# Counting edges for pairs of nodes: one 98-column matmul over 128 edges a pair, and one-hots compared in interleaved blocks of 16 pairs

**Profiler page.** The page is one execution under the profiler, slowest core; times in us unless marked ns, Lnnn a source line. Parts: engine busy times, 40 slices in busy tenths (PEclk is TensorE's granted clock), DMA queues, the critical chain, the costliest instruction groups (busy, mean ns, idle before and its releaser), DMA issues. The chain is left out here.

```text
span 3201.8 us, 56468 instructions
## 1 busy us (share of the span) xinstructions
PE 2775.3 (87%) x16803; PEld 2220.9 (69%) x16804; DVE 1736.5 (54%) x5215; ACT 866.4 (27%) x1733; POOL 571.9 (18%) x497
## 2 busy tenths in 40 slices
PE   2786899999999999998999998698888855999987
PEld 1454788888888888887999997355555533555554
DVE  5434988888898989871111111466666542333332
ACT  1332333333333333330000000122222122444443
POOL 3544000000000000000000000102222232555554
PEclk9898999999999999998999999699888877999999
DMA  4331111111111111112232322702211201333333
GB/s 132 104 93 31 40 59 46 58 48 57 50 55 57 49 58 46 58 48 89 94 102 97 101 98 72 246 23 59 56 58 46 77 28 28 57 54 54 56 53 45
DMA packets 168895, 214.99 MB, mean 67 GB/s; under 512 B 31558, under 2 KB 146382, under 8 KB 168344
## 3 DMA queue, kind: packets, MB, share of 16 engines
q1 hardware_dynamic: 140068, 176.12, 16.8%
q0 software_dynamic: 28784, 38.36, 6.5%
HBM read 119.81 MB, written 94.62 MB: 67 GB/s over the span
## 5 line engine op out<-in xcount | busy, mean ns | idle before, releaser
L808 PE MATMUL ph<-yh,counts 128*128 128x258 f16 x2401 | 569.4, 274 | 31.5 <-issue 30.3
L912 DVE TENSOR_SCALAR hot_key<-iota_key,key 128x392 f16<-128x392 f16 x2352 | 566.7, 320 | 50.4 <-PE pc L798 44.5
L809 PE MATMUL pl<-yl,counts 128*128 128x256 f16 x2401 | 567.4, 273 | 0.0
L861 ACT ACTIVATE counts<-pc 128x392 fp8e4<-128x392 f32 x784 | 389.8, 497 | 607.2 <-PE pc L798 602.4
L798 PE MATMUL pc<-hot_key,hot_lo 128*128 128x392 f16 x2352 | 521.2, 331 | 20.6 <-DVE hot_key L912 14.8
L1046 PE MATMUL h_ph<-y2h,whole 128*128 128x256 f16 x2401 | 525.7, 273 | 7.5 <-DMA whole<-adj 7.5
L1047 PE MATMUL h_pl<-y2l,whole 128*128 128x256 f16 x2401 | 525.6, 273 | 0.0
L808 PEld LDWEIGHTS ph<-yh,counts 128*128 128x128 fp8e4 x2401 | 349.7, 146 | 60.9 <-issue 46.8
L798 PEld LDWEIGHTS pc<-hot_key,hot_lo 128*128 128x128 f16 x2352 | 316.1, 147 | 80.8 <-DVE hot_key L912 32.9
L809 PEld LDWEIGHTS pl<-yl,counts 128*128 128x128 fp8e4 x2401 | 351.0, 146 | 14.9 <-issue 0.3
L1046 PEld LDWEIGHTS h_ph<-y2h,whole 128*128 128x128 fp8e4 x2401 | 349.4, 146 | 7.9 <-issue 7.5
(11 more groups left out here) (286 smaller groups left out, 3461.4 us busy)
## 6 DMA issues: line engine op xcount, KB each, us to landing
adj<-counts SPq DMA_DIRECT2D x49, 784.0 KB, 3.3
whole<-adj SPq DMA_DIRECT2D x49, 784.0 KB, 4.7
we<-in_ffn_W SPq DMA_DIRECT2D x16, 512.0 KB
xb<-in_x SPq DMA_DIRECT2D x7, 896.0 KB, 5.9
acc<-xr SPq DMA_DIRECT2D x7, 896.0 KB
xnt<-xnt_sb SPq DMA_DIRECT2D x14, 448.0 KB, 4.1
xt<-xnt SPq DMA_DIRECT2D x49, 128.0 KB, 2.0
acc_in<-acc SPq DMA_DIRECT2D x49, 128.0 KB, 2.0
```

The lines of the kernel that those rows point to most:

```text
L808: nc.tensor.matmul(ph[:, 0:D + 2], counts[b][:, :, hi], yh[:, hi, :], start=(hi == 0), stop=(hi == TILES - 1))
L809: last = nc.tensor.matmul(pl[:, 0:D], counts[b][:, :, hi], yl[:, hi, :], start=(hi == 0), stop=(hi == TILES - 1))
L861: nc.scalar.activation(counts[b][:, g * GN:(g + 1) * GN, :].rearrange("p n h -> p (n h)"), pc[g % BANKS][:, 0:GC], ACT.Copy, scale=1.0 / C ...
L912: last = nc.vector.tensor_scalar(hot_key[:, g % ONEHOTS, c, :], iota_key[:], key[:, g, c:c + 1], None, ALU.is_equal)
```

**Starting point.**

| what | value |
|---|---|
| time, median of 3 runs | 3204.03 us (3202.16 to 3204.82) |
| profiled execution: time, span | 3203.4 us, 3201.8 us |
| TensorE matmul busy | 2775.3 us (87%) |
| TensorE weight load busy | 2220.9 us (69%) |
| VectorE busy | 1736.5 us (54%) |
| ScalarE busy | 866.4 us (27%) |
| GpSimd busy | 571.9 us (18%) |
| counting matmuls | 2352, 331 ns each on record |
| key one-hots on VectorE | 2352, 320 ns each on record |

**Task.**

```python
def _mean_aggregate(x, src, tgt, num_nodes):
    summed = jax.ops.segment_sum(x[src], tgt, num_segments=num_nodes)
    count = jax.ops.segment_sum(jnp.ones((src.shape[0],), x.dtype), tgt, num_segments=num_nodes)
    return summed / jnp.maximum(count, 1.0)[:, None]

def _sage_conv(x, src, tgt, W_l, b, W_r):
    agg = _mean_aggregate(x, src, tgt, x.shape[0])
    return agg @ W_l + b + x @ W_r

h = jax.nn.relu(_sage_conv(x, src, tgt, W1_l, b1, W1_r))
return _sage_conv(h, src, tgt, W2_l, b2, W2_r)
```

**Modification.** A destination tile is now 64 pairs of nodes. Each pair has a window of its own of 128 edges, which starts exactly at its first edge, and one matmul of 98 columns (2 nodes x 49); four pairs (quads) fill what was one group's part of a PSUM bank. The starts of the pairs are searched for on VectorE in the phase that normalizes the rows, from a group's 384 gathered edges, and 28 indirect gathers of 128 edges take the place of 84 of 32 edges. Keys are scaled by 2^-10 and held in f16. One-hots of 16 pairs are compared by two instructions, with the pair as the innermost index, so that both matmul operands are read with a step of 16 elements; the four blocks of a tile have buffers of their own.

```diff
-CHUNKS = 3
-GE = CHUNKS * P
+GE = 3 * P
+QUADS = 4
+PN = GN // QUADS
+PC = PN * TILES
 GC = GN * TILES
+TP = GROUPS * QUADS
+BLOCK = 16
+BLOCKS = TP // BLOCK
...
+            def starts(r):
+                dve.wait_ge(n_groups[r % 2], r // 2 * 16 + 16)
+                for q in range(QUADS):
+                    last = nc.vector.tensor_scalar(ahead[:, q, :], group[r % 2][:, :, 1], limit[:, r, q:q + 1], 0.0,
+                                                   ALU.is_lt, ALU.add, accum_out=first[:, r, q:q + 1])
...
             def step(s, last=False):
+                starts(s)
...
+    hot_key = [sb(f"hot_key{i}", [P, PC, BLOCK], F16) for i in range(BLOCKS)]
+    hot_lo = [sb(f"hot_lo{i}", [P, P, BLOCK], F16) for i in range(BLOCKS)]
+    lows, keys = (a[:].rearrange("p r g q -> p (r g q)") for a in (lo_all, key_all))
...
-    HEAD, LOOK, LOWS = 3, 7, 10
+    HEAD, LOOK = 1, 2
...
             def multiply(t, b, g):
-                pe.wait_ge(c_hot, t * GROUPS + (g + 1))
+                pe.wait_ge(c_hot, t * BLOCKS + (g * QUADS // BLOCK + 1))
                 pe.wait_ge(c_evac, t * GROUPS + (g + 1))
-                for c in range(CHUNKS):
-                    last = nc.tensor.matmul(pc[g % BANKS][:, 0:GC], hot_lo[b][:, :, g * CHUNKS + c],
-                                            hot_key[:, g % ONEHOTS, c, :], start=(c == 0), stop=(c == CHUNKS - 1))
+                for q in range(QUADS):
+                    k, i = divmod(g * QUADS + q, BLOCK)
+                    last = nc.tensor.matmul(pc[g % BANKS][:, q * PC:(q + 1) * PC], hot_lo[k][:, :, i], hot_key[k][:, :, i],
+                                            start=True, stop=True)
                 last.then_inc(c_group, 1)
...
-            def lows(t, b):
-                nc.vector.tensor_tensor(hot_lo[b][:], iota_lo[:],
-                                        lo_all[:, bass.ds(t * GROUPS, GROUPS), :].rearrange("p g c -> p (g c)")
-                                        .unsqueeze(1).to_broadcast([P, P, GROUPS * CHUNKS]), ALU.is_equal)
...
-            def onehots(t, g):
-                dve.wait_ge(c_group, t * GROUPS + (g + 1))
-                for c in range(CHUNKS):
-                    last = nc.vector.tensor_scalar(hot_key[:, g % ONEHOTS, c, :], iota_key[:], key[:, g, c:c + 1],
-                                                   None, ALU.is_equal)
+            def onehots(t, k, first=False):
+                if not first:
+                    dve.wait_ge(c_group, (t - 1) * GROUPS + (k + 1) * BLOCK // QUADS)
+                for to, steps, values, n in ((hot_lo[k], iota_lo, lows, P), (hot_key[k], iota_key, keys, PC)):
+                    last = nc.vector.tensor_tensor(to[:], steps[:],
+                                                   values[:, bass.ds(t * TP + k * BLOCK, BLOCK)].unsqueeze(1)
+                                                   .to_broadcast([P, n, BLOCK]), ALU.is_equal)
                 last.then_inc(c_hot, 1)
...
             def step(t, b, first=False, last=False):
-                if not last:
-                    keys(t + 1)
-                for g in range(GROUPS):
-                    if g == HEAD and not first:
+                for k in range(BLOCKS):
+                    if k == HEAD and not first:
                         head(t - 1)
-                    if g == LOOK:
+                    if k == LOOK:
                         look(t, b)
-                    if g == LOWS and not last:
-
-                        lows(t + 2, b)
                     if not last:
-                        onehots(t + 1, g)
+                        onehots(t + 1, k)
                 if not first:
                     tail(t - 1)
```

More of the change, by code:

```diff
@@ L39 @@
 GROUPS = P // GN
-CHUNKS = 3
-GE = CHUNKS * P
-EROW = 32
-WROWS = GE // EROW
+GE = 3 * P
+QUADS = 4
+PN = GN // QUADS
+PC = PN * TILES
 GC = GN * TILES
+TP = GROUPS * QUADS
+BLOCK = 16
+BLOCKS = TP // BLOCK
 ROW = 400
@@ L61 @@
 LO_SCALE = 2048.0
-FAR = -1.0e6
-ONEHOTS = 4
+KS = 2.0 ** -10
+FAR = 1.0e6 * KS
 BANKS = 2
@@ L77, in program @@
         d = dict(
-            edges=dram("edges", [(N_EDGES + GE) // EROW, 2 * EROW], F32),
+            edges=dram("edges", [2 * (N_EDGES + GE) // P, P], F32),
             adj=dram("adj", [TILES, P, TILES * P // 4], I32),
@@ L120, in program @@
         with ExitStack() as graph:
-            keep["window"] = sb(graph, "window", [P, STILES, WROWS], I32)
+            keep["start"] = sb(graph, "start", [P, STILES], F32)
             run(edge_phase, t_in, keep)
[L123 to L126, removed]
+            keep["lo_all"] = sb(graph, "lo_all", [P, STILES, P, QUADS], F16)
+            keep["key_all"] = sb(graph, "key_all", [P, STILES, P, QUADS], F16)
+            keep["iota_key"] = sb(graph, "iota_key", [P, PC, BLOCK], F16)
+            keep["iota_lo"] = sb(graph, "iota_lo", [P, P, BLOCK], F16)
             keep["yh"] = sb(graph, "yh", [P, TILES, D + 2], F16)
@@ L135, in program @@
             with ExitStack() as windows:
-                keep["keybase"] = sb(windows, "keybase", [P, STILES * P, CHUNKS], F32)
-                keep["gathered"] = sb(windows, "gathered", [P, STILES, GE, 2], F32)
+                keep["keybase"] = sb(windows, "keybase", [P, P, QUADS], F32)
+                keep["gathered"] = sb(windows, "gathered", [P, STILES, QUADS, P, 2], F32)
                 run(norm_phase, t_in, keep)
@@ L165, in edge_phase @@
     pair = sb("pair", [EP, ELEN, 2], F32)
-    pad = sb("pad", [P, CHUNKS, 2], F32)
+    pad = sb("pad", [P, GE // P, 2], F32)
     first_i = sb("first_i", [1, ROWS], I32)
@@ L177, in edge_phase @@
     within = sb("within", [P, STILES], F32)
[L178 to L181, removed]
     spread = mem.enter_context(nc.psum_tensor("spread", [P, 512], F32))
@@ L224, in _ @@
             nc.gpsimd.memset(keep["ident"][:], 0.0).then_inc(e_const, 1)
-            nc.gpsimd.iota(steps[:], [[0, STILES], [1, WROWS]], base=0, channel_multiplier=0,
-                           allow_small_or_imprecise_dtypes=True).then_inc(e_const, 1)
             pool.wait_ge(e_const, 6)
@@ L233, in _ @@
                                         bass.IndirectOffsetOnAxis(ap=row_i[:, r:r + 1], axis=0)).then_inc(e_rows, 16)
-            pool.wait_ge(e_const, 8)
+            pool.wait_ge(e_const, 7)
             pool.wait_ge(e_rows, 16 * STILES)
@@ L277, in _ @@
             nc.vector.tensor_scalar(src_i[:], src_i[:], 7, None, ALU.logical_shift_right).then_inc(e_split, 1)
-            nc.vector.tensor_scalar(dst_i[:], dst_i[:], TILES, None, ALU.mult).then_inc(e_split, 1)
             nc.vector.tensor_copy(pair[:, :, 0], lo_i[:]).then_inc(e_split, 1)
+            dve.wait_ge(e_split, 3)
+            nc.vector.tensor_scalar(pair[:, :, 1], src_i[:], KS, None, ALU.mult).then_inc(e_split, 1)
             dve.wait_ge(e_split, 4)
-            nc.vector.tensor_tensor(pair[:, :, 1], src_i[:], dst_i[:], ALU.add).then_inc(e_split, 1)
+            nc.vector.scalar_tensor_tensor(pair[:, :, 1], dst_f[:, 0:ELEN], TILES * KS, pair[:, :, 1], ALU.mult, ALU.add)\
+              .then_inc(e_split, 1)
             dve.wait_ge(e_rows, 16 * STILES)
@@ L290, in _ @@
             dve.wait_ge(e_search, 5)
-            nc.vector.scalar_tensor_tensor(start_f[:], below[:], float(ROW), within[:], ALU.mult, ALU.add)\
+            nc.vector.scalar_tensor_tensor(keep["start"][:], below[:], float(ROW), within[:], ALU.mult, ALU.add)\
               .then_inc(e_search, 1)
             dve.wait_ge(e_search, 6)
[L294 to L304, removed]
 def norm_phase(nc, sem, mem, d, t_in, keep):
@@ L338, in norm_phase @@
     tmp = sb("tmp", [P, 2], F32)
+    group = [sb(f"group{i}", [P, GE, 2], F32) for i in range(2)]
+    group_at = sb("group_at", [P, STILES], I32)
+    limit = sb("limit", [P, STILES, QUADS], F32)
+    ahead = sb("ahead", [P, QUADS, GE], F32)
+    first = sb("first", [P, STILES, QUADS], F32)
+    pair_at = sb("pair_at", [P, STILES, QUADS], I32)
     scale = sb("scale", [P, 2], F32)
@@ L346, in norm_phase @@
     n_w, n_b = sem("n_w"), sem("n_b")
-    n_gather = sem("n_gather", pool_dma=True)
+    n_groups, n_gather = [sem(f"n_groups{i}", pool_dma=True) for i in range(2)], sem("n_gather", pool_dma=True)
+    n_limit, n_at, n_first, n_pairs = sem("n_limit"), sem("n_at"), sem("n_first"), sem("n_pairs")
     n_const = sem("n_const")
@@ L409, in _, with find, collect @@
             iota = lambda *a, **k: nc.gpsimd.iota(*a, allow_small_or_imprecise_dtypes=True, **k)
+            iota(limit[:], [[P * QUADS, STILES], [1, QUADS]], base=0, channel_multiplier=QUADS).then_inc(n_limit, 1)
+            flat = d["edges"]
+            def find(r):
+                pool.wait_ge(n_at, 1)
+                if r >= 2:
+                    pool.wait_ge(n_pairs, r - 1)
+                pool.indirect_dma_start(group[r % 2][:].rearrange("p n c -> p (n c)"), None, flat,
+                                        bass.IndirectOffsetOnAxis(ap=group_at[:, r:r + 1], axis=1)).then_inc(n_groups[r % 2], 16)
+            def collect(r):
```

(105 more changed lines are left out.)

**Outcome.** The edit cost 4.7% of the run time.

The changed kernel takes 3355.14 us (median of four runs, 3352.67 to 3358.94) beside 3204.43 us for the kernel before, now the median of four runs too: a ratio of 1.0474, 95% interval 1.0458 to 1.0489. The forecast was 3108 us, between 3045 and 3170 us; the time lies on the other side.

A forecast was written before the change was run, and what follows sets the result against it. TensorE was taken to set the pace: counting saves 2.9 us a tile, new waiting takes back 0.8 to 1 us, leaving 1.9 us x 49 = 93 us. Predicted 3108 us, between 3045 and 3170 us.

The forecast's parts named there:

- the middle: Counting matmul of 98 columns on TensorE: 80 ns, between 42 and 110 ns; 5.1 us a tile, 2.9 us less.
- the upper bound: Counting matmul of 98 columns: at most the 110 ns each of the sums matmuls with strided weights.
- The strongest way to slower: Counting: 32-byte stride in both operands exposes weight loads, 147 ns a matmul, 1.4 us more a tile, about 3275 us; slower 0.08.
- That TensorE sets the pace: Stage of the change: TensorE sets the pace at 22.6 us a tile before the change; VectorE has less work.
- the columns as its measure: Counting on TensorE: by columns alone a 98-column matmul would take 42 ns, 2.7 us a tile.
- VectorE's share: One-hot comparisons on VectorE: 14464 elements a tile, 7.9 us instead of 15, about 2.0 us a block.
- The wait at block 1: TensorE wants block 1 at 4.7 us, ready some 5.5 us into a tile: 0.8 to 1 us new waiting.
- The phases ahead: Filling the first tile gets some microseconds shorter, turning the windows some longer; pair-start searches fit VectorE's idle time.
- turning: Turning the windows: some microseconds longer.
- The searches for the starts of the pairs: On VectorE: should fit its idle time under the projections.

**Why the prediction was wrong.**

**The cause.** A counting matmul with 98 columns takes 0.18 us, where one with 392 columns took 0.167 us, because its moving operand is read from an array whose innermost index is the pair, so that one column lies 32 bytes behind the other. With the key one-hots laid out pair by pair and nothing else moved on TensorE, it takes 0.058 us and the kernel 3083.17 us, 3.8% less than before the change; with the weights laid out so in their place it stays at 0.17 us and the kernel at 3352.22 us (one run), and with both laid out so it takes 0.045 us. The loss is 64 x 0.18 - 48 x 0.167 = 3.5 us for each of 49 tiles, 172 us, of which the stage shows 163.

**The step that failed.** The prediction took 80 ns for a matmul of 98 columns with weights of its own; it measured 180 ns. It chose the middle between its columns alone (42 ns) and the 110 ns at which the sums matmuls followed each other. It named those as the upper bound, because their weights are read with a step too. That bounds the weights' step and says nothing of the other operand: the sums matmuls, and the counting matmuls before the change, read their moving columns side by side. No row of the kernel before shows a moving operand with a step in f16, so the middle was no estimate, and the range should have been open on that side. 100 ns more for each of 3136 matmuls are 314 us, more than the whole distance between forecast and result (247 us); the wait of 0.8 to 1 us a tile, 39 to 49 us in all, that was also forecast did not come.

**The strongest way to slower** came nearest, but for another reason: it named the step of 32 bytes in both operands, at 147 ns a matmul and 3275 us, and blamed the weight load. That its number lies on the right side is in part luck. The step of the weights costs 0.013 us (0.058 against 0.045 us with neither step), and what it costs is nearly hidden beside the columns.

**That TensorE sets the pace, and the columns as its measure.** The first held: between 400 and 1400 us no counting matmul waited for its one-hots. The second fell: with a quarter of the columns in a matmul, each column cost over four times as much (1.8 ns in place of 0.43).

**VectorE's share.** One-hots were put at 7.9 us a tile, from the pace of the low one-hots before; they took 8.7 us. The relief bought nothing, since VectorE then waited 11.7 us a tile for results of TensorE.

**The wait at block 1.** The one-hots of a tile are made in four blocks of 16 pairs. For the second one, block 1, a wait of 0.8 to 1 us a tile was forecast, as VectorE compares it only behind the head (combining the sums) of the tile before. With slow counting TensorE came for the block only 1.0 us after it was ready. With the key one-hots side by side TensorE did wait there, 1.2 us a tile, and 0.4 us at block 0. But 0.8 us of the 1.2 is the slower comparison of the keys in that layout (1785 in place of 970 ns), and counting at 0.058 us also came for the block sooner than at the forecast 0.08 us. So the place of the wait was right. What is left of it, some 0.4 us, suggests that its size was put too high, but no run shows it at the forecast pace.

**The phases ahead.** Some microseconds less at the first tile and some more in turning were forecast; the first counting matmul came 10.0 us earlier. The searches for the starts of the pairs were expected to fit VectorE's idle time; its busy time in the first 260 us grew from 116.5 to 131.3 us, and the stage still started earlier.

**What to carry to other kernels.**

A layout that suits the engine that writes an array is paid for by the engine that reads it: interleaving 16 pairs kept VectorE's comparison of a block's keys at 970 ns, where side by side it takes 1785 ns, and made each TensorE column three to four times as dear (1.8 ns against 0.6 or less). Before counting a matmul by its columns, look at the distance between the columns of the moving operand; here 32 bytes apart cost 1.8 ns each, 8 bytes 0.9 ns, side by side 0.46 to 0.6 ns, while the weights' step of 32 bytes cost 0.013 us a matmul. Where two engines want opposite layouts, price both from measured rows: the keys side by side cost VectorE 3.3 us a tile, most of which it had to spare (TensorE then waited 1.6 us a tile for one-hots), and took 7.8 us off TensorE's counting. With both operands side by side TensorE counts fastest, but VectorE becomes the limit and the kernel takes 3229.24 us (one run), no less than before the change.

**What the runs showed that was not expected.**

Weights of its own for each matmul of 98 columns cost next to nothing: 0.045 us a matmul without any step, where the columns alone, at the pace of 392 in 0.167 us, are 0.042 us. That holds for four of them between longer matmuls; a long row of them was not run.

With both one-hots laid out pair by pair, the clock was low behind some of the waits for one-hots. In the stretch right behind one of 2.45 us the granted clock was 0.50, that is 1.2 GHz, and one sums matmul followed the other at 0.21 us where it is 0.11 us at 2.4 GHz. (A row has the stretch and its length; us busy of TensorE's matmuls, its weight loads, VectorE, ScalarE and GpSimd; granted clock, DMA share, GB/s.)

```profile
799.05:801.50 2.45, 0.00 (x1) 0.01 (x1) 2.45 (x3) 0.00 (x0) 0.00 (x0) 1.00 0.00 0
801.71:804.93 3.22, 3.22 (x24) 2.60 (x21) 3.22 (x2) 0.99 (x2) 0.00 (x0) 0.50 0.00 0
804.93:808.00 3.07, 3.07 (x31) 2.84 (x29) 3.07 (x3) 1.27 (x3) 0.00 (x0) 0.98 0.00 0
...
615.20:618.40 3.20, 3.20 (x40) 3.17 (x37) 3.20 (x2) 1.88 (x5) 0.00 (x0) 1.00 0.00 0
```

In the first three stretches TensorE did nothing for 2.45 us, then ran at half the clock, then nearly at the full one. Behind another wait of the same 2.45 us, which ended at 615.00 us, the clock stayed at 1.00 (last row), so the length of one wait does not settle it; what does is open. The mean from 400 to 1300 us was 0.94, where the other kernels have 1.00.

The comparison by broadcast along the innermost index is slower on VectorE: 1785 ns for 1568 elements against 970, and 2288 ns for 2048 against 1222. Why TensorE reads columns that lie apart more slowly no run shows; the runs show the price at three distances. Whether a step of 16 bytes in the moving operand lies between those of 8 and 32 was not tried.
